# Expert up and gate products moved ahead of the routing, with their results kept in DRAM until the down products

**Profile.** One profiled execution on the slowest core, in us unless ns is written; L12 is line 12 of the kernel. 1 busy time (PEld: TensorE's weight loads), 2 busy tenths in 40 slices (PEclk: granted clock), 3 DMA queues, 4 the chain that ended last, 5 costly groups with the idle time before them and its releaser, 6 DMA issues.

```text
span 2469.1 us, 46929 instructions
## 1 busy us (share of the span) xinstructions
PE 2151.7 (87%) x15920; PEld 1473.3 (60%) x15920; DVE 1936.9 (78%) x4182; ACT 1107.4 (45%) x3106; POOL 903.2 (37%) x753
## 2 busy tenths in 40 slices
PE   5899999999999998999899999999996004999999
PEld 3576666666666666666666666666664002666665
DVE  4578789978997899799889978998877996555554
ACT  2455555555555555555455555555553000222222
POOL 1354445444444454455445444444542000000000
PEclk9899999999999999999999999999998555999999
DMA  3000000000000000000000000000002100000000
GB/s 104 1 1 1 1 8 2 1 4 8 1 1 4 8 1 4 6 4 1 4 8 2 1 4 8 2 1 4 8 2 77 51 0 4 11 8 12 11 8 9
DMA packets 17822, 24.50 MB, mean 10 GB/s; under 512 B 4337, under 2 KB 11249, under 8 KB 17329
## 3 DMA queue, kind: packets, MB, share of 16 engines
q1 hardware_dynamic: 17584, 21.48, 3.1%
HBM read 13.87 MB, written 6.03 MB: 8 GB/s over the span
## 4 chain that ended last, share of the span: by engine, by line
PE 56%; DVE 28%; issue 10%; POOL 2%; ACT 2%; DVEq 0%; DMA 0%; SPq 0%; POOLq 0%; ACTq 0%
PE banks L927 12%; PE banks L941 8%; PE banks L958 5%; PE banks L1253 4%; PE banks L1230 4%; PE banks L1232 4%; DVE nmax L1430 3%; PE banks L838 3%; DVE pTe L1449 3%; DVE pTo L1449 2%; PE banks L842 2%; POOL prob L424 2%; PE banks L849 2%; DVE qT L1805 2%; DVE qT L1806 1%
## 5 line engine op out<-in xcount | busy, mean ns | idle before, releaser
L424 POOL TENSOR_TENSOR prob<-prob,rec 128x768 f32<-128x768 f32 (+3 forms) x480 | 621.3, 1295 | 537.9 <-DVE rec L1439 537.6
L630 ACT ACTIVATE prob<-banks,nmax 128x384 f32<-128x384 f32 (+3 forms) x960 | 506.6, 534 | 435.7 <-DVE nmax L1430 434.2
L1430 DVE TENSOR_REDUCE nmax<-banks 128x2 f32<-128x768 f32 (+3 forms) x512 | 416.8, 814 | 93.6 <-PE banks L927 90.4
L941 PEld LDWEIGHTS banks<-cst,prob 128*128 128x128 f32 x2496 | 291.2, 142 | 213.5 <-issue 118.1
L941 PE MATMUL banks<-cst,prob 128*128 128x128 f32 x2496 | 359.9, 277 | 42.9 <-DVE pTe L1449 17.8
L927 PE MATMUL banks<-k1T,qT 128*128 128x128 f32 (+3 forms) x1024 | 376.0, 449 | 0.0
L927 PE MATMUL banks<-k3T,qT 128*128 128x128 f32 (+3 forms) x1024 | 361.2, 435 | 0.0
L1449 DVE COPY pTo<-banks 128x512 f32<-128x512 f32 (+1 forms) x256 | 243.3, 950 | 61.8 <-PE banks L941 58.8
L430 POOL TENSOR_TENSOR qk<-ra,rb 128x512 f32<-128x512 f32 x128 | 173.9, 1358 | 270.4 <-DVE rb L1315 270.4
L927 PEld LDWEIGHTS banks<-k3T,qT 128*128 128x128 f32 x1024 | 186.2, 192 | 101.6 <-issue 61.2
L769 ACT ACTIVATE pTe<-banks,bup 128x512 f32<-128x512 f32 x128 | 87.9, 687 | 301.0 <-PE banks L1230 301.0
(11 more groups left out here) (258 smaller groups left out, 3583.9 us busy)
## 6 DMA issues: line engine op xcount, KB each, us to landing
x2dram<-attT SPq DMA_DIRECT2D x8, 256.0 KB, 2.0
pTo<-x2dram SPq DMA_DIRECT2D x1, 2048.0 KB, 9.6
prob<-prob SPq DMA_DIRECT2D x48, 32.0 KB, 1.8
wide<-in_w_up SPq DMA_DIRECT2D x1, 1024.0 KB, 11.6
wide<-in_w_gt SPq DMA_DIRECT2D x1, 1024.0 KB, 13.5
out_x<-xn SPq DMA_DIRECT2D x4, 256.0 KB, 2.3
out_x<-sq SPq DMA_DIRECT2D x4, 256.0 KB, 2.3
score_dram<-probT SPq DMA_DIRECT2D x7, 128.0 KB, 2.5
```

Source lines behind the costliest of these rows:

```text
L424: pool.tensor_tensor(p, p, rec[:, u % 2].unsqueeze(2).to_broadcast([P, 2, span(u)]), ALU.mult)\
L630: ins = act.activation(probs(u)[:, a], score_tiles(u)[:, a], ACT.Exp, bias=nmax[:, u % 2, a:a + 1], accum_out=den[:, u % 2, a:a + 1])
L941: mm = pe.transpose(turn_tiles(u)[:, a, tile(kb)], probs(u)[:, a, tile(kb)], ident)
L1430: dve.tensor_reduce(nmax[:, u % 2], score_tiles(u), AX.X, ALU.max, negate=True).then_inc(maxed.sem, 1)
```

**Old kernel.**

| what | us |
|---|---|
| median of three runs (range) | 2469.28 (2467.03 to 2470.29) |
| the profiled execution, its span | 2470.87, 2469.1 |
| TensorE busy | 2151.7 (87% of the span) |
| VectorE busy | 1936.9 (78%) |
| ScalarE busy | 1107.4 (45%) |
| GpSimd busy | 903.2 (37%) |
| mean granted TensorE clock | 0.949 of full speed |

**Computes.**

```python
router_scores = jax.nn.softmax(xt @ Wr + br, axis=-1)          # 4096 tokens x 64 experts
# per expert: sort the 4096 scores, sum them in groups of 64, keep the best 1024 groups of all
fs = _grouped_routing_scores(router_scores)                    # 0 where not kept, rows divided by their sum
up = jnp.einsum('td,edh->teh', xt, Wup) + bup
gate = jnp.einsum('td,edh->teh', xt, Wgate) + bgate
h = jax.nn.silu(up) * gate * fs[:, :, None]
out = jnp.einsum('teh,ehd->td', h, Wdown) + fs @ bdown
x = x + out
```

**Change tried.** The up and gate products move into the stretch between the last attention weights and the routing's end: unit 0 goes ahead of the last turning of probabilities, a few units between the steps that close attention, units up to 76 ahead of the counting rounds, one behind each round, and the rest behind. ScalarE evicts both products (silu for up, a biased copy for gate), GpSimd multiplies them, and each pair of units (512 KB) is stored to DRAM from one of four buffers. The expert weights and tokens are loaded earlier, into buffers that attention has done with. Once the routing weights are there, they are split into three bfloat16 parts for all tokens at once; then each unit needs the selection product, one VectorE product with the hidden values, which come back from DRAM through a ring of six buffers, and the four down products. Two PSUM banks take the sums in turn. The loops over pairs of batches become straight code.

```diff
+HALVES = 2
+UNITS = B * HT
+PAIRS = UNITS // 2
+NSTAGE, NRING = 4, 6
+BEFORE = {"last turn": 1, "project": 2, "x2T": 6, "router": 7, "runs": 9, "count": 76}
+BEFORE["above"] = BEFORE["count"] + 8 + 1 + 4
+BEFORE["lower"] = BEFORE["above"] + 3
...
+        x2nT = [qk[:].rearrange("p a b c -> p (a b c)"), flat(pTo[:])[:, 0:NBLK * T]]
+        silu = [ra[:].rearrange("p a b -> p (a b)"), rb[:].rearrange("p a b -> p (a b)")]
+        values = v13[:].rearrange("p a b c d e -> p (a b c d e)")
+        stages = [values[:, 0:2 * T], values[:, 2 * T:4 * T],
+                  flat(pTo[:])[:, 4 * T:6 * T], flat(pTo[:])[:, 6 * T:8 * T]]
+        ring = [x2nT[0][:, 0:2 * T], x2nT[0][:, 2 * T:4 * T], score[:, 0:2 * T], score[:, 2 * T:4 * T],
+                x2nT[1][:, 0:2 * T], x2nT[1][:, 2 * T:4 * T]]
+        hT = [silu[0], silu[1], k1T[:]]
+        fpart = flat(pTe[:]).bitcast(BF16).rearrange("p (i c) -> p i c", i=3)
+        frest = sortB
+        fsel = [t.bitcast(BF16).rearrange("p (g c) -> p g c", g=EXPERTS // SORT)
+                for t in (flat(prob[:])[0:3 * SORT, 0:HALF], sortA[0:3 * SORT])]
+        def stage(n):
+            return stages[n // 2 % NSTAGE][:, n % 2 * T:(n % 2 + 1) * T]
+        def hidden(n):
+            return ring[n // 2 % NRING][:, n % 2 * T:(n % 2 + 1) * T]
...
+            last = B * NG - 1
+            sp.wait_ge(pe_sel.sem, pe_sel.at(last, 1))
+            sp.dma_start(wup, w_up).then_inc(ld_up.sem, 16)
+            sp.dma_start(wgt, w_gt).then_inc(ld_up.sem, 16)
+            sp.wait_ge(spilled.sem, 16 * (B - 1))
+            sp.wait_ge(act_tk.sem, act_tk.at(last, TT))
+            sp.dma_start(x2nT[0].rearrange("p (b c) -> p b c", b=NBLK),
+                         x2dram[0:NBLK].rearrange("b p c -> p b c")).then_inc(ld_x2[0].sem, 16)
...
+            sp.dma_start(wdn.rearrange("p (m c) -> p m c", m=HT), w_dn.rearrange("(m p) c -> p m c", p=P))\
+                .then_inc(ld_e.sem, 16)
+            sp.wait_ge(summed.sem, summed.at(last, TT))
+            sp.dma_start(x2nT[1][:, 0:(NBLK - 1) * T].rearrange("p (b c) -> p b c", c=T),
+                         x2dram[NBLK:B - 1].rearrange("b p c -> p b c")).then_inc(ld_x2[1].sem, 16)
+            sp.wait_ge(pe_y.sem, pe_y.at(last, 1))
+            sp.dma_start(selw[0:3 * SORT], select).then_inc(ld_sel.sem, 16)
...
+            def place(c):
                 for i in range(3):
...
+                    sp.wait_ge(fsplit.sem, 5 * c + 2 * i + 1)
+                    for half in range(HALVES):
+                        for e in range(EXPERTS // SORT):
+                            a = half * EXPERTS + e * SORT
+                            sp.dma_start(fsel[half][i * SORT:(i + 1) * SORT, e, chunks[c]],
+                                         fpart[a:a + SORT, i, chunks[c]]).then_inc(placed[c].sem, 16)
+            def bring(p):
+                if p == 0:
+                    sp.wait_ge(pe_gt.sem, NBLK * HT)
+                if p == 2:
+                    sp.wait_ge(fsplit.sem, 1)
+                if p == 4:
+                    sp.wait_ge(pe_gt.sem, UNITS)
+                if p >= NRING:
+                    sp.wait_ge(h_ready.sem, 2 * (p - NRING) + 2)
+                sp.wait_ge(hidden_kept[p % NSTAGE].sem, 16 * (p // NSTAGE + 1))
+                sp.dma_start(ring[p % NRING], hidden_dram[p]).then_inc(hidden_back[p % NRING].sem, 16)
+            for p in range(2):
+                bring(p)
+            for c in range(len(chunks)):
+                place(c)
+            for p in range(2, PAIRS):
+                bring(p)
...
+            for n in range(UNITS):
+                pool.wait_ge(act_silu.sem, n + 1)
+                pool.wait_ge(act_gt.sem, n + 1)
+                pool.tensor_tensor(stage(n), stage(n), silu[n % 2], ALU.mult).then_inc(hidden_made.sem, 1)
+            for k in range(B):
+                pool.wait_ge(y_scaled.sem, k + 1)
+                rows = yout[k % 2][:].rearrange("p t c -> p (t c)")
+                pool.tensor_tensor(rows, rows, xres[:, k * TT:(k + 1) * TT, :].rearrange("p t c -> p (t c)"),
+                                   ALU.add).then_inc(y_ready.sem, 1)
...
+            def keep(p):
+                act.wait_ge(hidden_made.sem, 2 * p + 2)
+                act.dma_start(hidden_dram[p], stages[p % NSTAGE]).then_inc(hidden_kept[p % NSTAGE].sem, 16)
+            def hidden_out(first, count):
+                for n in range(first, count):
+                    m = n % HT
+                    act.wait_ge(pe_up.sem, n + 1)
+                    if n >= 2:
+                        act.wait_ge(hidden_made.sem, n - 1)
+                    act.activation(silu[n % 2], bank(n % 2), ACT.Silu, bias=bup[:, m:m + 1]).then_inc(act_silu.sem, 1)
+                    if n % 2 and n >= 3:
+                        keep((n - 3) // 2)
+                    act.wait_ge(pe_gt.sem, n + 1)
+                    if n // 2 >= NSTAGE:
+                        act.wait_ge(hidden_kept[n // 2 % NSTAGE].sem, 16 * (n // 2 // NSTAGE))
+                    act.activation(stage(n), bank(GATE_BANK[n % 2]), ACT.Identity, bias=bgt[:, m:m + 1])\
+                        .then_inc(act_gt.sem, 1)
             att_out(B * NG - 1)
+            hidden_out(0, BEFORE["x2T"])
             x2T_out(B - 1)
+            hidden_out(BEFORE["x2T"], BEFORE["router"])
             router_exp(B - 1)
...
+            hidden_out(BEFORE["router"], BEFORE["runs"])
             runs_out(B - 1, True)
...
+            hidden_out(BEFORE["runs"], BEFORE["above"])
             act.wait_ge(above_ready.sem, 1)
             act.activation(sortB, above, ACT.Copy, accum_out=cabove[:]).then_inc(above_counted.sem, 1)
...
+            hidden_out(BEFORE["above"], UNITS)
+            keep(PAIRS - 1)
+            for k in range(B):
+                act.wait_ge(y_ready.sem, k + 1)
+                act.dma_start(out.rearrange("(b t p) c -> b p t c", t=TT, p=P)[k], yout[k % 2][:])\
+                    .then_inc(stored[k % 2].sem, 16)
+            for i in range(2):
+                act.wait_ge(stored[i].sem, 16 * B // 2)
...
+            def hidden_in(first, count):
+                for n in range(first, count):
+                    bk, m = divmod(n, HT)
+                    if n == 0:
+                        pe.wait_ge(ld_up.sem, 2 * 16)
+                        pe.wait_ge(ld_x2[0].sem, 16)
+                        pe.wait_ge(weighed.sem, weighed.at(it, NU))
+                    if n == NBLK * HT:
+                        pe.wait_ge(ld_x2[1].sem, 16)
+                    if n == (B - 1) * HT:
+                        pe.wait_ge(ld_x2[2].sem, 16)
+                    rows = x2nT[bk // NBLK][:, bk % NBLK * T:(bk % NBLK + 1) * T]
+                    if n >= 2:
+                        pe.wait_ge(act_silu.sem, n - 1)
+                    pe.matmul(bank(n % 2), wup[:, m * P:(m + 1) * P], rows, start=True, stop=True)\
+                        .then_inc(pe_up.sem, 1)
+                    if n == 1:
+                        pe.wait_ge(att_ready.sem, att_ready.at(it, 1))
+                    if n >= 2:
+                        pe.wait_ge(act_gt.sem, n - 1)
+                    pe.matmul(bank(GATE_BANK[n % 2]), wgt[:, m * P:(m + 1) * P], rows, start=True, stop=True)\
+                        .then_inc(pe_gt.sem, 1)
             turn(it, NU - 2)
+            hidden_in(0, BEFORE["last turn"])
             turn(it, NU - 1)
             weigh_values(it, NG - 1, TT - 1)
+            hidden_in(BEFORE["last turn"], BEFORE["project"])
             project(it, NG - 1)
+            hidden_in(BEFORE["project"], BEFORE["x2T"])
             x2T_in(B - 1)
+            hidden_in(BEFORE["x2T"], BEFORE["router"])
             router_in(B - 1)
+            hidden_in(BEFORE["router"], BEFORE["runs"])
             runs_in(B - 1)
...
+            hidden_in(BEFORE["runs"], BEFORE["count"])
             for n in range(len(SCORE_ROUNDS) + 1 + len(INDEX_ROUNDS)):
                 width = 1 if n == len(SCORE_ROUNDS) else CAND
                 pe.wait_ge(cnt_ready.sem, n + 1)
                 pe.matmul(bank(4)[:, 0:width], K("ones"), cnt[:, 0:width], start=True, stop=True).then_inc(pe_cnt.sem, 1)
+                hidden_in(BEFORE["count"] + n, BEFORE["count"] + n + 1)
             n += 1
             for m, c in (("pair", 0), ("lower", 1)):
                 n += 1
                 pe.wait_ge(cnt_ready.sem, n)
                 pe.matmul(bank(4)[:, c:c + 1], K(m), cnt[:, c:c + 1], start=True, stop=True).then_inc(pe_cnt.sem, 1)
+                if c == 0:
+                    hidden_in(BEFORE["above"], BEFORE["lower"])
             pe.wait_ge(above_counted.sem, 1)
             pe.matmul(bank(5)[:, 0:1], K("pair"), cabove[:], start=True, stop=True).then_inc(pe_cnt.sem, 1)
...
+            hidden_in(BEFORE["lower"], UNITS)
...
+            def weight_in(n):
+                bk, m = divmod(n, HT)
+                half, jj = divmod(bk, NBLK)
+                if n == 0:
+                    pe.wait_ge(ld_sel.sem, 16)
```

(199 more changed lines are left out.)

**Predicted.** TensorE was taken to bound the kernel: 1885 + 220 us of moved products, plus 33, gives about 2138; then 143, some 13 and 8 us give 2302. Predicted 2300 us, between 2268 and 2350.

**After the run.** Faster: a run takes 3.2% less time than it did.

The kernel after takes 2388.54 us (median of four runs, 2385.54 to 2390.41); beside it the kernel before took 2468.16. The ratio is 0.9676, with a 95% interval of 0.966 to 0.9691: about 80 us are saved, where 169 were forecast, and 2388.54 lies above the forecast range of 2268 to 2350.

A forecast was written before the change was run, and what follows sets the result against it.

The forecast's parts named there:

- the end of the gap: Before the down products: TensorE's moved work from 1885 us plus 33 us of extras ends at about 2138 us.
- 220 us of up and gate products: TensorE, ahead of the expert loop: 128 units at 1.72 us, moved into a gap of 200 us, at full clock.
- 33 us for the closing work, the counting and waits: In the gap: estimate for closing attention work, thirteen counting rounds alternating with a unit, and waits at the router.
- the limit of the gap: Ahead of the expert loop: TensorE's 220 us exceed the 200 us gap, so TensorE becomes the limit there.
- a milder slip: VectorE's sort slowed by GpSimd, or reads at half rate: costs 20 to 50 us; no separate chance given.
- GpSimd's 1.27 us fit beside TensorE's 1.72 us a unit: In the gap: a GpSimd product of 1.27 us a unit fits under TensorE's 1.72 us.
- the stretch of down products: Behind the gap: 143 us of TensorE units, some 13 for block-opening products, 8 for fill and the end.
- The slow way that was named: Storing and returning pairs singly at 4.9 us: keeping ends at 2199, return 314 us later, 2520 in all; called unlikely.

**Why the prediction was right in direction and wrong in size.**

**The main cause of the missing 86 us** (the down products were forecast to begin at 2138 us and began at 2223.55). The products of silu and gate that GpSimd makes in the gap block VectorE's sort steps, which read two operands from SBUF, and the sort lies on the path to the routing: TensorE waits 61.7 us for the first count behind it. The sort takes 179.2 us after the change and 111.0 us before it. With nothing changed but GpSimd's product cut to one column, it takes 111.1 us, and the kernel 2299.72 us instead of 2388.54.

**The step that failed** is the end of the gap, forecast at 2138 us: 220 us of up and gate products from 1885 on, and 33 us for the closing work, the counting and waits. It took TensorE for the limit of the gap and put a slower sort at nothing, as if the sort kept the pace that it had when GpSimd was idle. With the product cut to one column the down products began at 2137.96 us, TensorE waited 3.0 us at most for a count, and it was at work on up and gate products until they began; with fills about as long as the product in its place they began at 2147.0. So the sum, and TensorE as the limit, were right for a sort that is not disturbed; that the first of these starts meets the forecast to the microsecond is luck, as the 33 us were an estimate. Between the profiles of the kernel after and of the one with the one-column product, the difference of 85.6 us splits into 2.6 for a later start of the sort, 68.1 for the sort, and 15.0 for the counting and what follows it.

**A danger seen, but priced too low.** The prediction named a sort slowed by GpSimd as a milder slip of 20 to 50 us, without a row for it. The runs give the price: 67 products start within the sort after the change, and each holds VectorE up by 68.1 / 67 = 1.0 us on average, somewhat less than the 1.27 us that such a product takes by itself. With 36 more units put ahead of the counting, 36 more products fell into the sort, and it took 36.2 us longer: 1.0 us each again. That GpSimd's 1.27 us fit beside TensorE's 1.72 us a unit was the wrong comparison; the engine beside it that mattered was VectorE, with 111 us of sort.

**GpSimd's reads, not its being busy.** With each product replaced by three fills of a constant, which keep GpSimd as busy (1.3 us a unit) and write to SBUF but read nothing, the sort took 112.1 us instead of 179.2, and the kernel 2312.44 us. The Trainium skill, SBUF — State Buffer, section "Who interferes with whom", states that a VectorE instruction with two SBUF inputs contends with a GpSimd instruction that reads SBUF, and not with one that only writes it. This case agrees on both counts: 179.2 us of sort beside products, 112.1 us beside fills.

**What was right.** TensorE's work moved as forecast: the stretch of down products was put at 164 us and took 161.95. The store and the return of the hidden values cost nothing that can be seen there: with a sixteenth of the bytes that stretch took 163.6 us (one run). The slow way that was named, DMA at one pair at a time, did not come: loads of 512 KB landed 3.8 to 4.2 us after issue, but more than one was under way at a time: one that takes 4.1 us moves 128 GB/s, and in most slices of that stretch DMA moved 215 to 246 GB/s:

```profile
GB/s 217 173 108 146 168 148 146 170 126 126 186 147 113 18 0 0 0 0 84 85 84 84 127 199 261 210 130 317 231 236 225 245 215 224 246 224 217 239 144 21
...
qk<-hidden_dram SPq DMA_DIRECT2D x22, 512.0 KB, 4.1
k3T<-hidden_dram SPq DMA_DIRECT2D x22, 512.0 KB, 4.2
pTo<-hidden_dram SPq DMA_DIRECT2D x20, 512.0 KB, 3.8
```

These are the rates in 40 slices from 1885 to 2385 us, and the loads' issues. The stretch of down products is the last 13 slices.

**The hole in TensorE is a symptom.** After the change TensorE waits 61.7 us for the first count with 52 units left. With 36 of them put ahead of the counting the longest wait for a count fell to 16.2 us, but the sort grew to 215.4 us and the time fell only to 2383.14: each product that fills the hole also delays the sort.

**What to carry to other kernels.**

Before work is put on an engine that "has room", ask which other engine's steps it may hold up, and whether that engine is on the path. A GpSimd product with SBUF operands is not free beside a chain of VectorE steps with two SBUF operands: price it at about its own length on that chain, here 1.0 us of delay for each product of 1.27 us. Moving the product to another engine was not tried. In a trace it shows as two lengths of one and the same instruction (0.29 and 1.3 us), the long ones ending with the other engine's instruction; an experiment that shrinks one engine's operand and leaves all waits in place settles whether that instruction is the cause.

**What the runs showed of the hardware.**

The delay goes both ways: products of 1.27 us took 2.25 beside steps of 1.23 us, and these took 2.17 to 2.29. A pair took 2.21 us, against 1.27 + 1.20 = 2.47 one after another (steps alone follow each other every 1.20 us, 2051.35 to 2053.75 for two), so the two engines overlap by about a quarter of a microsecond. Even a product of one column did not go through at will: started beside a step of 2.28 us it took 1.78 us, and the next, started as that step ended, 0.19. This is the timeline of the kernel in which GpSimd's product was cut to one column:

```profile
1999.98 2.28 DVE L1710 TENSOR_TENSOR qT<-qT,k3T 64x2048 f32<-64x2048 f32 x1
2000.54 1.78 POOL L527 TENSOR_TENSOR v<-v,ra 128x1 f32<-128x1 f32 x1 [0.54 <-ACT v L785]
2002.28 0.19 POOL L527 TENSOR_TENSOR v<-v,rb 128x1 f32<-128x1 f32 x1
```

Steps of VectorE with a single operand differ among themselves. In the kernel after, a reduction of 128 x 512 took 0.69 us beside a product, as it does with the one-column product, but a cast of 128 x 512 took 1.38 us:

```profile
1900.03 1.45 POOL L527 TENSOR_TENSOR v<-v,rb 128x512 f32<-128x512 f32 x1
1900.39 0.69 DVE L1357 TENSOR_REDUCE st<-xn 128x4 f32<-128x512 f32 x1
...
2175.05 1.38 DVE L1799 CAST pTe<-qT 128x512 bf16<-128x512 f32 x1
```

The same cast took 0.43 us with the one-column product and 0.81 us beside the fills:

```profile
2088.46 0.43 DVE L1799 CAST pTe<-qT 128x512 bf16<-128x512 f32 x1
```

```profile
2097.69 0.81 DVE L1803 CAST pTe<-qT 128x512 bf16<-128x512 f32 x1
```

So to count operands is not enough to know which steps suffer, and fills, harmless to the sort, are not harmless to every step. The casts lie behind the sort and are few here; why they suffer and the reduction does not was not tested.
